# Decoder with six layers: row scales computed in the block that measures the rows, and the latent block's constants in another order

## The edit

The function `layernorm_scales` and its three blocks go. The Mamba block and the attention output block (which is used twice) aggregate, take the root and the reciprocal themselves. In Mamba the first 28 batches are aggregated ahead of the last group's additions to x, and the last 4 at the end; in the attention output block the two batches of one round are aggregated after the statistics of the next round. Each block also takes a root of eps on ScalarE into an unused column: at the end of the Mamba loop, and at the head of the attention output block. In the latent block the bias copy, the shift and the scaled key mask are made before the constants are filled; ScalarE and GpSimd wait for shift and mask alone, TensorE for the bias copy, and all wait for the constants later.

```diff
--- before.py
+++ after.py
@@ -181,27 +181,6 @@
             sp.dma_start(tile[:, :], w[source]).then_inc(self.loaded, 16)
 
 
-def layernorm_scales(nc, keep, name):
-
-    with ExitStack() as stack:
-        scope = Scope(nc, stack, name)
-        deviation = scope.sb("deviation", [S, B])
-        aggregated = scope.sem("aggregated")
-        rooted = scope.sem("rooted")
-        block = stack.enter_context(nc.Block())
-
-        @block.vector
-        def _(dve):
-            for b in range(B):
-                last = dve.bn_aggr(keep.moments[:, b, :], keep.stats[:, b, :])
-            last.then_inc(aggregated, 1)
-            dve.wait_ge(rooted, 1)
-            dve.reciprocal(keep.rstd[:, :], deviation[:, :])
-
-        @block.scalar
-        def _(act):
-            act.wait_ge(aggregated, 1)
-            act.activation(deviation[:, :], keep.moments[:, :, 1], ACT.Sqrt, bias=keep.eps[0:S, :]).then_inc(rooted, 1)
 KPH = 8
 
 
@@ -332,6 +311,8 @@
             sem(n) for n in ("decay_ready", "drive_ready", "state_ready", "read_out_ready", "summed"))
         skipped, gated, x_added = sem("skipped"), sem("gated"), sem("x_added")
         pair_ready = sem("pair_ready")
+        deviation, eps_root = sb("deviation", [S, B]), sb("eps_root", [S, 1])
+        measured, aggregated, rooted = sem("measured"), sem("aggregated"), sem("rooted")
         FIRST, SECOND = 1, 2
         PUSHES = N - 1
         LOADED = mamba_w.count
@@ -656,6 +637,9 @@
             decays(0, 0)
             decays(0, 1)
             all_groups(act, group)
+            act.activation(eps_root[:, :], keep.eps[0:S, :], ACT.Sqrt)
+            act.wait_ge(aggregated, 1)
+            act.activation(deviation[:, :], keep.moments[:, :, 1], ACT.Sqrt, bias=keep.eps[0:S, :]).then_inc(rooted, 1)
 
         @block.vector
         def _(dve):
@@ -716,7 +700,8 @@
                 dve.wait_ge(front_read[u % 2], used(g, u) + 1)
                 for k in range(2):
                     t = G * (g - 1) + 2 * half + k
-                    dve.bn_stats(row(keep.stats, t), row(keep.x, t))
+                    last = dve.bn_stats(row(keep.stats, t), row(keep.x, t))
+                last.then_inc(measured, 1)
 
             def group(g, at, final=False):
                 first = at == 0
@@ -748,9 +733,18 @@
             make_delta(0)
             make_drive(0, 0)
             all_groups(dve, group)
+            dve.wait_ge(measured, 2 * (GROUPS - 1))
+            for b in range(B - G):
+                dve.bn_aggr(keep.moments[:, b, :], keep.stats[:, b, :])
             for half in range(2):
                 add_to_x(GROUPS, half)
                 statistics(GROUPS, half)
+            dve.wait_ge(measured, 2 * GROUPS)
+            for b in range(B - G, B):
+                last = dve.bn_aggr(keep.moments[:, b, :], keep.stats[:, b, :])
+            last.then_inc(aggregated, 1)
+            dve.wait_ge(rooted, 1)
+            dve.reciprocal(keep.rstd[:, :], deviation[:, :])
 
 
 def cross_attention(nc, keep, name, ctx_t, weights, mask, masked_t, key_mask, agent, later):
@@ -1494,22 +1490,37 @@
 
         @block.scalar
         def _(act):
+            act.activation(eps_root[:, :], keep.eps[0:S, :], ACT.Sqrt)
             for i in range(GROUPS):
                 n = i % 2
                 reuse(act, out_done, 2 * (i - 1))
                 for c in range(DC):
                     act.wait_ge(turned, DC * i + c + 1)
                     act.activation(heads_t[n][:, c, :], turn_bank[n][c][:, 0:T], ACT.Copy).then_inc(turned_read, 1)
+            act.wait_ge(aggregated, 1)
+            act.activation(deviation[:, :], keep.moments[:, :, 1], ACT.Sqrt, bias=keep.eps[0:S, :]).then_inc(rooted, 1)
 
         @block.vector
         def _(dve):
+            def aggregate(u):
+                dve.wait_ge(measured, u + 1)
+                for b in (2 * u, 2 * u + 1):
+                    last = dve.bn_aggr(keep.moments[:, b, :], keep.stats[:, b, :])
+                return last
+
             for u in range(2 * GROUPS):
                 dve.wait_ge(out_done, u + 1)
                 rows = keep.x[:, 2 * u:2 * u + 2, :]
                 dve.tensor_tensor(rows, out_bank[u % 4][0:S, :].rearrange("p (b d) -> p b d", b=2), rows, ALU.add).then_inc(out_read, 1)
                 dve.wait_ge(out_read, u + 1)
                 for b in (2 * u, 2 * u + 1):
-                    dve.bn_stats(keep.stats[:, b, :], keep.x[:, b, :])
+                    last = dve.bn_stats(keep.stats[:, b, :], keep.x[:, b, :])
+                last.then_inc(measured, 1)
+                if u > 0:
+                    aggregate(u - 1)
+            aggregate(2 * GROUPS - 1).then_inc(aggregated, 1)
+            dve.wait_ge(rooted, 1)
+            dve.reciprocal(keep.rstd[:, :], deviation[:, :])
 
 
 class AgentValues:
@@ -1991,7 +2002,7 @@
         heads_psum, sums_psum = heads_bank[:, 0:S], heads_bank[:, S:2 * S]
         values_psum, out_psum, max_psum = front_bank[0:S, 0:LAT], front_bank[0:S, LAT:LAT + OUT], front_bank[:, LAT + OUT:LAT + OUT + S]
 
-        loaded, constants, widened, folded = weights.loaded, sem("constants"), sem("widened"), sem("folded")
+        loaded, constants, scaled_ready, widened, folded = weights.loaded, sem("constants"), sem("scaled_ready"), sem("widened"), sem("folded")
         normed_ready, residual_added = sem("normed_ready"), sem("residual_added")
         front_done, front_read = sem("front_done"), sem("front_read")
         keys_spread, queries_spread = sem("keys_spread"), sem("queries_spread")
@@ -2075,7 +2086,8 @@
                     add_residual(g + 1)
 
             pool.wait_ge(loaded, LOADED)
-            pool.wait_ge(constants, 4)
+            pool.wait_ge(scaled_ready, 2)
+            pool.wait_ge(constants, 2)
             add_residual(0)
             spread_keys(0, 0, 0)
             spread_queries(0, 0, 0)
@@ -2202,7 +2214,6 @@
                     turn_max(t)
 
             pe.wait_ge(loaded, LOADED)
-            pe.wait_ge(constants, 4)
             pe.wait_ge(widened, 1)
             for c in range(DC):
                 pe.matmul(front_bank[0:LAT, 0:E], wo_t[:, c, :], router[:, c, :], start=c == 0, stop=c == DC - 1)
@@ -2214,6 +2225,7 @@
                 turn_rows(0, c)
             project(0, 0, wk, KEY)
             project(0, 0, wq, QUERY)
+            pe.wait_ge(constants, 2)
             all_batches(pe, step)
 
         @block.scalar
@@ -2260,13 +2272,14 @@
                     normalise_rows(g + 2, (2 * (k % G) - 4, 2 * (k % G) - 3))
 
             act.wait_ge(loaded, LOADED)
-            act.wait_ge(constants, 4)
+            act.wait_ge(scaled_ready, 2)
             normalise_rows(0, range(G))
             for c in range(DC):
                 read_turned(0, 0, c)
             read_projected(0, 0, keys, bk, KEY)
             read_projected(0, 0, queries, bq, QUERY)
             normalise_rows(1, range(G))
+            act.wait_ge(constants, 2)
             all_batches(act, step)
 
         @block.vector
@@ -2316,6 +2329,10 @@
                 if has(t):
                     spread_max(t)
 
+            dve.wait_ge(loaded, LOADED)
+            dve.tensor_copy(bo_wide[:, :, :], bo[:, :].unsqueeze(2).broadcast_to([128, DC, S])).then_inc(widened, 1)
+            dve.scalar_tensor_tensor(shift[:, :], keep.moments[:, :, 0], -1.0, keep.rstd[:, :], ALU.mult, ALU.mult).then_inc(scaled_ready, 1)
+            dve.tensor_scalar(own_rows[:, :], own_rows[:, :], float(KPH) ** -0.5, None, ALU.mult).then_inc(scaled_ready, 1)
             for n in range(2):
                 dve.memset(values[n][:, :, :], 0.0)
             dve.memset(row_max[:, :, :], 0.0)
@@ -2325,10 +2342,6 @@
             for j in range(4):
                 last = dve.memset(own_ones[:, j, KPH * j:KPH * (j + 1)], 1.0)
             last.then_inc(constants, 1)
-            dve.scalar_tensor_tensor(shift[:, :], keep.moments[:, :, 0], -1.0, keep.rstd[:, :], ALU.mult, ALU.mult).then_inc(constants, 1)
-            dve.wait_ge(loaded, LOADED)
-            dve.tensor_scalar(own_rows[:, :], own_rows[:, :], float(KPH) ** -0.5, None, ALU.mult).then_inc(constants, 1)
-            dve.tensor_copy(bo_wide[:, :, :], bo[:, :].unsqueeze(2).broadcast_to([128, DC, S])).then_inc(widened, 1)
             dve.wait_ge(folded, 1)
             dve.tensor_copy(wo[:, D:OUT], front_bank[0:LAT, 0:E])
             dve.tensor_tensor(out_bias[:, D:OUT], front_bank[0:S, E:2 * E], out_bias[:, D:OUT], ALU.add).then_inc(widened, 1)
@@ -2779,14 +2792,11 @@
         middle = SwitchAndAgentWeights(keep.scope, slots[1], t)
         second = AttentionWeights(keep.scope, slots[0], "x1_", t, False)
         latent = LatentWeights(keep.scope, slots[1], t)
-        layernorm_scales(nc, keep, "n2_")
         cross_attention(nc, keep, "xa0_", t["ctx_t"], first, t["mask"], t["mask_t"], None, None, middle)
-        layernorm_scales(nc, keep, "n3_")
         with ExitStack() as held:
             agent = AgentValues(Scope(nc, held, "agent_"))
```

(1 more changed line is left out.)

## What the kernel has to compute

```python
def _layernorm(x, axis=-1, eps=1e-05):
    m = jnp.mean(x, axis=axis, keepdims=True)
    v = jnp.var(x, axis=axis, keepdims=True)
    return (x - m) / jnp.sqrt(v + eps)
...
    x = x + _L0_attn_ref(_layernorm(x, axis=-1), ...)    # selective scan (Mamba)
    x = x + _L0_xattn_ref(_layernorm(x, axis=-1), ctx_1024, ctx_1024, mask_1x1xSxS2_if1, ...)    # cross attention
    x = x + _L0_ffn_ref(_layernorm(x, axis=-1), ...)    # switch feed-forward
    x = x + _L1_attn_ref(_layernorm(x, axis=-1), ...)    # agent attention
    x = x + _L1_xattn_ref(_layernorm(x, axis=-1), ctx_1024, ctx_1024, mask_BxS2_bf1, ...)    # cross attention
    x = x + _L1_ffn_ref(_layernorm(x, axis=-1), ...)    # latent attention, then mixture of experts
    return x
```

## Where the time went without the edit

| | |
|---|---|
| time, median of 3 (lowest to highest) | 2947.89 us (2945.72 to 2950.24) |
| profiled execution: time / span | 2950.42 us / 2948.6 us |
| TensorE matmul busy | 2644.4 us, 90% |
| VectorE busy | 2015.1 us, 68% |
| ScalarE busy | 1550.7 us, 53% |
| GpSimd busy | 444.1 us, 15% |
| mean granted TensorE clock, whole span | 0.938 |
| TensorE busy from 741 to 748 us / 1487 to 1495 us / 2316 to 2326 us | 0.29 / 0.00 / 1.74 us |
| granted clock there | 0.71 / 0.78 / 0.58 |
| granted clock from 748 to 760 us / 1495 to 1510 us / 2326 to 2345 us | 0.74 / 0.66 / 0.50 |

### Its profile

How to read it: one execution, slowest core, us unless ns; L and a number is a source line. 1 busy time by engine, 2 the same in 40 slices (tenths; PEclk the granted TensorE clock), 3 DMA queues, 4 the chain that set the end, 5 groups by cost and what they waited for, 6 DMA issues and landing times. The chain is left out here.

```text
span 2948.6 us, 60064 instructions
## 1 busy us (share of the span) xinstructions
PE 2644.4 (90%) x20638; PEld 1726.5 (59%) x20639; DVE 2015.1 (68%) x4533; ACT 1550.7 (53%) x3053; POOL 444.1 (15%) x450
## 2 busy tenths in 40 slices
PE   6799999996799999999887899999998899969993
PEld 3344444443476766766675477777776555556662
DVE  2699999989577777777665477777776465653334
ACT  2666666663366666666454476666665233302222
POOL 0000000000300000000022311111110133234441
PEclk9999999998899999999887799999999799969997
DMA  4000000000100000000000100000000300011125
GB/s 116 0 1 0 0 0 0 0 0 0 41 23 21 16 21 21 16 21 16 1 15 4 43 22 21 21 21 21 21 21 6 129 14 15 21 29 65 62 62 168
DMA packets 57937, 80.70 MB, mean 27 GB/s; under 512 B 8880, under 2 KB 47058, under 8 KB 57490
## 3 DMA queue, kind: packets, MB, share of 16 engines
q1 hardware_dynamic: 51778, 62.69, 7.5%
q0 software_dynamic: 6048, 16.52, 1.8%
HBM read 63.59 MB, written 15.60 MB: 27 GB/s over the span
## 5 line engine op out<-in xcount | busy, mean ns | idle before, releaser
L1315 DVE CUSTOM_DVE_ANT_0 xa_h_scores<-xa_h_score_bank,xa_h_added 112x375 f32<-112x375 f32 x1024 | 518.3, 545 | 145.9 <-PE xa_h_score_bank L1250 131.4
L1409 ACT ACTIVATE xa_h_probs<-xa_h_scores,xa_h_negmax 112x375 f32<-112x375 f32 x1024 | 563.2, 602 | 0.8 <-DVE xa_h_negmax L1322 0.6
L1262 PEld LDWEIGHTS xa_h_turn_bank<-keep_ident,xa_h_probs 112*125 112x125 f32 x3072 | 395.9, 189 | 91.7 <-DVE xa_h_probs_t L1329 23.1
L1262 PE MATMUL xa_h_turn_bank<-keep_ident,xa_h_probs 112*125 112x112 f32 x3072 | 435.7, 278 | 9.3 <-DVE xa_h_probs_t L1329 9.0
L1329 DVE COPY xa_h_probs_t<-xa_h_turn_bank 125x448 f32<-125x448 f32 x512 | 319.2, 623 | 148.3 <-PE xa_h_turn_bank L1262 135.1
L1415 ACT ACTIVATE xa_h_probs_t<-xa_h_turn_bank 125x448 f32<-125x448 f32 x256 | 139.1, 543 | 299.4 <-PE xa_h_turn_bank L1262 299.3
L679 DVE TENSOR_TENSOR_SCAN mb_state<-mb_decay,mb_drive 128x1792 f32<-128x1792 f32 x64 | 248.6, 3884 | 0.8 <-ACT mb_decay L613 0.3
L1250 PE MATMUL xa_h_score_bank<-xa_h_keys,xa_h_queries 32*112 32x375 f32 x2048 | 230.9, 520 | 10.8 <-DVE xa_h_row_max L1315 10.1
L1275 PEld LDWEIGHTS xa_h_sums_bank<-xa_h_probs_t,xa_h_values 125*32 125x32 f32 x6144 | 141.1, 110 | 154.1 <-DVE xa_h_probs_t L1329 148.9
L474 PE MATMUL mb_y_bank<-mb_read_out,keep_ident 128*128 128x448 f32 x448 | 197.9, 589 | 34.1 <-DVE mb_read_out L695 23.8
L1275 PE MATMUL xa_h_sums_bank<-xa_h_probs_t,xa_h_values 125*32 125x112 f32 x6144 | 201.4, 264 | 14.4 <-issue 6.1
(11 more groups left out here) (361 smaller groups left out, 4127.7 us busy)
## 6 DMA issues: line engine op xcount, KB each, us to landing
xa_context<-in_ctx_t SPq DMA_DIRECT2D x64, 375.0 KB, 3.1
lm_w<-in_m_w SPq DMA_DIRECT2D x16, 512.0 KB, 9.9
lm_e_wide<-lm_result_rows SPq DMA_DIRECT2D x8, 896.0 KB, 9.8
keep_x<-in_x SPq DMA_DIRECT2D x4, 896.0 KB, 16.9
lm_latent_rows<-lm_rows SPq DMA_DIRECT2D x8, 448.0 KB, 3.3
out_x<-keep_x SPq DMA_DIRECT2D x8, 448.0 KB, 6.7
xa_mask_raw<-in_key_mask SPq DMA_DIRECT2D x1, 1312.5 KB
mb_f_pw<-in_pw SPq DMA_DIRECT2D x1, 1024.0 KB
```

Source lines behind the costliest of these rows:

```text
L1262: last = pe.transpose(turn_bank[(par + kc) % 2][0:KP, g * S:(g + 1) * S], probs[par][:, g, kc * KP:(kc + 1) * KP], keep.ident[0:S, 0:S])
L1315: dve.tensor_tensor_reduce(scores[par][:, g, :], score_bank[g][0:S, 0:SK], added[s][:, :], 1.0, -BIG, ALU.add, ALU.max, row_max[par][:, g: ...
L1409: act.activation(probs[par][:, g, :], scores[par][:, g, :], ACT.Exp, bias=negmax[s][:, G * c + g:G * c + g + 1]).then_inc(probs_ready, 1)
```

## Expected

Where the change acts, a serial chain between stages was taken as the bound, not throughput. Savings of 8.8 + 1.6 - 0.6 = 9.8 us off the kernel before gave 2938 us, range 2933 to 2943.

## Measured

About level: a run takes 0.22% less time than it did.

With the change the kernel takes 2941.22 us (median of 17 runs, 2937.48 to 2943.74); the kernel before took 2947.28 us (median of 17 runs beside them). The ratio is 0.9978, 95% interval 0.9971 to 0.9986: 6 to 7 us less (4.1 to 8.5 by the interval). The profiled execution took 2941.53 us, its span 2939.7 us.

A forecast was written before the change was run, and what follows sets the result against it.

The forecast's parts named there:

- The boundaries are on the path, one for one: Between stages a serial chain runs with TensorE idle, so all time saved there is on the path.
- 2.7 to 3.2 us saved at each of three boundaries, 8.5 to 9 us in all: From last statistics to next block, about 5 us shrinks to 1.8 to 2.3; second boundary taken to be the same.
- Aggregations moved forward hide: In the measuring blocks, about 0.14 us per two batches should hide, since VectorE idles between rounds.
- The table load at the head of the attention output block costs 0.3 us each: ScalarE's load delays that block's first copy by under 1 us, mostly hidden; 0.3 us charged each, 0.6 in the sum.
- 1.6 us at the latent head: In the latent block, row normalisation starts at 0.7 instead of 2.14 us, first transposes at 2.8 instead of 4.42.
- Half-speed stretches may grow by 24 us and take 12 us back: Strongest way to no gain: half-speed stretches behind the boundaries grow, giving 2950 us; no chance of its own stated.
- Sum 9.8 us, all of it at the end: Over the kernel, 8.8 at boundaries + 1.6 at the latent head - 0.6 for table loads, all on the path.
- the 0.2% that the prediction set as its mark: Whole kernel: faster by over 0.2% given 0.83, within 0.2% 0.14, slower 0.03.

The follow-up runs named there:

- One block put back: Changed kernel with the third block of scales put back in front of the latent block, making the same numbers once more: 2944.69 us, ratio 0.9986.
- the latent part alone: Kernel before with only the latent block's edits of the change, its three blocks of scales kept: 2939.65 us, ratio 0.9978.
- whole change, with filler matmuls: Changed kernel plus unread TensorE matmuls, 18 behind the attention output block's last projection and 2 behind the latent block's folding: 2944.06 us, ratio 0.9980.

## Looking back

### Why the prediction was right in its direction and range, and where its sum was off

The main cause of the gain is the shorter serial chain at the three stage boundaries, above all the aggregations that went from it into time in which VectorE was idle. Running each old block of scales four times added 32.9 us there and 34.5 us at the end (29.8 to 39.2), so time at a boundary is on the path. Scales made in the measuring blocks, without the latent part, took 2941.36 us against 2946.88, as fast as the whole change. Moving only the aggregations back behind the last statistics cost 5.2 us by the medians or 4.4 by the ratios to the kernel before, with 5.5 us to be read at the boundaries.

Point by point:

- *The boundaries are on the path, one for one.* Right, by nine added blocks (34.5 for 32.9 us). One block put back agrees (3.5 us by the medians, 2.4 by the ratios, for 3.65), but is near the scatter.
- *2.7 to 3.2 us saved at each of three boundaries, 8.5 to 9 us in all.* A little too much: 2.21, 2.64 and 2.97 us, 7.82 in sum. (Three times 2.7 to 3.2 is 8.1 to 9.6, so the sum was also given too narrowly.) Of the first, the way out of the Mamba block was priced at 0.75 to 1.25 us and took 1.63, though it had taken 1.28 before the change. The four remaining aggregations took 0.38 us where 0.3 was counted.
- *Aggregations moved forward hide.* Right. In the last rounds of the attention output block VectorE's additions come every 1.73 us (1489.09 to 1490.82), as before (1484.47 to 1486.20), and the 28 in Mamba (1.96 us) end 2.11 us before the next addition can start. The whole block took 38.5 us with them and without them at a granted clock of 0.92.
- *The table load at the head of the attention output block costs 0.3 us each.* It costs nothing. From the first transpose to the first projection it is 3.01 us before and 3.02 after; ScalarE copies 0.35 us later than before, under the transposes of the second group. At a granted clock of 0.95 the block took 37.16 us without the load and 37.12 with it. The Trainium skill, ScalarE: Activation LUTs, section "What ACT_TABLE_LOAD costs", gives about 1283 ns for such a load; the trace has 1.28 us, and agrees.
- *1.6 us at the latent head.* Right as a local figure, 1.63 us (4.42 to 2.79). Whether it reaches the end is not shown: the latent part alone brought 6.5 us, together with the scales it brought nothing measurable, and no run lengthened this head alone.
- *Half-speed stretches may grow by 24 us and take 12 us back.* A smaller part of this came. The mean granted clock of the profiled execution fell from 0.938 to 0.936, some 10 us more at half clock (an estimate from the two means: 0.001 of clock is 5.9 us at half clock in 2941 us).
- *Sum 9.8 us, all of it at the end.* This step failed. The local saving was 9.45 us, the end shows 6.5 by the ratio (4.1 to 8.5) and 6.1 by the medians. The time still fell into the range, which is 10 us wide. The gain of 0.22% (0.14 to 0.29) stands just beyond the 0.2% that the prediction set as its mark, so that part was near.

How far the local sums hold is best seen over all the kernels. Saved at the three boundaries and at the latent head, from each kernel's own trace; saved at the end by its ratio to the kernel before, with the 95% interval; and mean granted clock of its runs (the kernel before has 0.937), all but the last column in us:

| kernel | at the boundaries and the head | at the end | clock |
|---|---|---|---|
| whole change | 9.45 | 6.5 (4.1 to 8.5) | 0.936 |
| scales in the measuring blocks alone | 7.7 | 8.0 (4.7 to 11.2) | 0.938 |
| whole change, aggregations last | 4.0 | 2.1 (-0.6 to 4.7) | 0.937 |
| whole change, third block put back | 5.8 | 4.1 (1.5 to 6.8) | 0.936 |
| whole change, with filler matmuls | 6.5 | 5.9 (3.2 to 8.6) | 0.939 |
| latent part alone | 1.6 | 6.5 (3.5 to 9.1) | 0.940 |

Four of the six agree with their sum. The whole change brought less than its sum, the latent part alone much more. Two things lie outside the sum.

The first is TensorE's clock, and it fits both misses. It is granted at two levels, 1.2 and 2.4 GHz, and a mean of 0.936 is a mixture of them. Among the runs of the changed kernel two took 2937.5 us at 0.938 and two 2943.0 us at 0.935, which is 1.8 us for each 0.001. By that rate (an estimate) the latent part alone, 0.003 above the kernel before, gains 5.5 us on top of its 1.6, where 6.5 were measured; the whole change, 0.001 below, keeps 7.6 of its 9.45 us, which lies in its interval. It does not fit the kernel with filler matmuls, which by its clock should have gained 10 us and gained 5.9. So the clock is the likely cause of the shortfall, and it is not shown.

What moves the clock was not found. In the first 40 us of the latent loop it was 0.72 in the kernel before, 0.71 in the changed kernel, 0.91 with the latent part alone and 0.91 with the blocks four times; the length of the pause ahead of the loop doesn't order these, and one block put back, 3.65 us more of pause, left 0.71. Much of the scatter comes about where the change does nothing. In the two profiled executions Mamba to its last statistics was 2.7 us longer after the change (745.41 against 742.72) and the first attention 4.1 us (744.09 us at a clock of 0.97 against 739.95 at 0.98). But with the code of before Mamba took 748.17 us in the kernel with the blocks four times, and the first attention 743.45 us at 0.97. So these stages got longer in that execution, but not by the change.

The second is a wait of TensorE at which code is loaded. In the kernel before, TensorE stood still once for 4.4 us in the latent loop, and the stage loaded 15 packets of instructions from 2400 to 2520 us where the changed kernel loads 7. Six kernels with either half of the change load 62 or 63 packets in all and lack the stall; the two with the old latent code behind the old blocks load 71 and have it, 4.4 and 3.8 us. In those two traces it is paid: at a like clock the loop takes 241.9 us with it and 236.6 without (0.72 and 0.71 in its first 40 us), 236.7 with it and 231.6 without (0.91 in both). The Trainium skill, Runtime: NRT & Kernel Launch, section "Instruction fetch mechanics", says that instruction memory is refilled in 16 KiB blocks and that a taken branch whose target isn't there waits for its block. The trace agrees on the size (1.16 MB in 71 packets, 16 KB each), and three packets came in the 9 us around the stall. That the stall is this wait is plausible and not shown, as no run moved the code alone.

What stays open is whether the stall is in every execution of the kernel before. If it were, the change should have gained 9.45 + 4.4 = 13.9 us and gained 6.5; the kernels of the table from the second to the fifth row should have gained 12.1, 8.4, 10.2 and 10.9 us, each above its interval. Only the latent part alone would fit (6.0 for 6.5), and its clock explains it as well. So either most executions lack the stall, or something that no run shows takes as much back.

### What to carry to other kernels

At a boundary where all engines wait for each other, price every serial piece from the timeline, and move what needs only earlier data, here 28 or 30 of 32 aggregations, into idle time ahead of the boundary: that gave more than the block entry that went. A sum of a few microseconds in 3000 should carry a wide range even when each term is right to 0.5 us, because the clock and the loading of code differ between kernels by as much again. When a part alone gains four times its local saving, compare the mean clocks first, then look for a wait with no releaser and compare the counts of instruction loads; and test each explanation on every kernel that was run, not only on the one that asked for it.

### What the runs showed of the hardware

- The way out of one block into the next took 0.69 to 0.87 us behind a short block (1.05 once), 1.12 to 1.29 us behind a long one, and 1.61 to 1.63 us behind Mamba with the scales in it.
- Stretches of the same code differ by up to 5 us between executions: Mamba took 742.72, 744.08 and 748.17 us to its last statistics in three kernels in which its code and all ahead of it is that of before, at granted clocks of 0.94, 0.94 and 0.93.
- The attention output block took 37.1 to 37.2 us where it was granted 0.95 and 38.4 to 38.5 us where it was granted 0.92, whatever else was in it.
- Within one kernel the shorter executions tend to have the higher mean clock (2937.5 us at 0.938, 2943.0 us at 0.935). Between kernels this did not always hold: with filler matmuls on TensorE the clock was 0.939 instead of 0.936, and the time by its ratio no better (0.9980 against 0.9978).
- A loop on the device stood still once, for 3.8 to 4.4 us, with 8 loads of instructions more in the stage; edits elsewhere in the kernel removed it.
